# Graph attention over a dense adjacency matrix: half of the codes made by GpSimd, 12 of 64 blocks by ScalarE, exponents in place, and a tail of 6, 4 and 2 tiles

### What does this kernel compute?

```python
h = relu(layernorm(x))                                  # 8192 x 64
s1 = (h @ W) @ a[:64];  s2 = (entity @ W) @ a[64:]
scores = s1[:, None] + s2[None, :]
e = where(scores > 0, scores, 0.2 * scores)
e = where(adj > 0, e, -9e15)
weighted = softmax(e, axis=1) @ entity
out = x + elu(weighted + h)
```

### Which lines change?

- The groups are 4, six times 8, and then 6, 4 and 2 tiles (ten groups instead of nine). A group's columns are no longer a multiple of 512, so helpers cut each half to its width.
- `expo` and `sumsT` are gone: VectorE writes the exponent into the slot of `weights`, ScalarE takes Exp in place, in a ring of 5 slots instead of 4; the sums go through a free part of `u_rows`.
- Three adjacency buffers instead of two, and codes are made two chunks ahead instead of one.
- From the second group on, the codes of every second tile are made by GpSimd, as min(adj, 1) written as bytes (0 or 1), not by Sign (so the shifts of these tiles get another sign, scale and edge value, kept in `edge_byte` and `edge_sign`; the row work has one more small operation).
- 12 of 64 blocks skip VectorE instead of 6, in all but the last three groups.
- GpSimd's finishing of a group is cut into ten parts, placed among its codes.

```diff
-    SIZES = [4] + [8] * 7 + [4]
+    SIZES = [4] + [8] * 6 + [6, 4, 2]
...
-    NA, NZ, NW = 2, 2, 4
+    NA, NW = 3, 5
+    AHEAD = 2
...
-    ON_ACT = (9, 19, 29, 39, 49, 59)
+    ON_ACT = tuple(2 * n + 1 for n in range(32) if n % 8 in (1, 3, 5))
...
-        expo = sb("expo", [P, NZ, GR])
         weights = sb("weights", [P, NW, GR])
-        sumsT = sb("sumsT", [P, GR])
...
         def on_act(s):
-            return s // NJ < NG - 2 and s % NJ in ON_ACT
+            return s // NJ < NG - 3 and s % NJ in ON_ACT
...
+        def on_pool(q):
+            return chunks[q][0] > 0 and chunks[q][2] % 2 == 1
...
+            def make_code(q):
+                g, c, k = chunk_of(q)
+                pool.wait_ge(adj_here[q % NA], 16 * (q // NA + 1))
+                old = NC * g + c - RING
+                if old >= 0:
+                    pool.wait_ge(masked, JC * (old + 1))
+                else:
+                    pool.wait_ge(ln_step, 5)
+                pool.tensor_scalar(codes[:, code_slot(g, c), k, :].bitcast(U8), adj_buf[:, q % NA, :], 1.0, 0.0,
+                                   ALU.min, ALU.max).then_inc(pool_coded, 1)
...
+            PLACES = {4: 0, 8: 1, 12: 2, 16: 3, 32: 4, 40: 5, 44: 6, 48: 7, 52: 8, 58: 9}
+            for q in range(first_chunk[1], NQ):
+                pool.wait_ge(maxed, q - 1)
+                if on_pool(q):
+                    make_code(q)
+                for s in range(steps_by(q - 1), steps_by(q)):
+                    if s // NJ == 0 and s % NJ == 0:
+                        load_rows(0)
+                    if s // NJ > 0 and s % NJ in PLACES:
+                        finish(s // NJ - 1, PLACES[s % NJ])
+                        if PLACES[s % NJ] == 9:
+                            load_rows(s // NJ)
...
-                if last_user[s] is not None:
-                    act.wait_ge(summed, summed_by[last_user[s]])
                 if on_act(s):
+                    if last_user[s] is not None:
+                        act.wait_ge(summed, summed_by[last_user[s]])
...
-                    nc.scalar.activation(weights[:, n, cols], expo[:, dve_count[s] % NZ, 0:w], ACT.Exp,
+                    nc.scalar.activation(weights[:, n, cols], weights[:, n, cols], ACT.Exp,
                                          bias=s2_cols[:, j:j + 1]).then_inc(weights_ready, 1)
...
-            make_code(0)
+            for q in range(AHEAD):
+                make_code(q)
             for q in range(NQ):
-                if q + 1 < NQ:
-                    make_code(q + 1)
+                if q + AHEAD < NQ and not on_pool(q + AHEAD):
+                    make_code(q + AHEAD)
...
-                if dve_count[s] >= NZ:
-                    dve.wait_ge(weights_ready, on_dve[dve_count[s] - NZ] + 1)
-                dve.scalar_tensor_tensor(out=expo[:, dve_count[s] % NZ, 0:w], in0=u_rows[:, g % 2, 0:w],
+                n, cols = weight_slot(s)
+                if last_user[s] is not None:
+                    dve.wait_ge(summed, summed_by[last_user[s]])
+                dve.scalar_tensor_tensor(out=weights[:, n, cols], in0=u_rows[:, g % 2, 0:w],
                                          scalar=v_cols[:, j:j + 1], in1=masked_ps[:, s % 2, 0:w],
                                          op0=ALU.max, op1=ALU.add).then_inc(exponent_ready, 1)
```

More of the change, by code:

```diff
@@ L37, in graph_attention_kernel @@
     TINY = 1e-30
-    EDGE_BYTE, BARE_BYTE = 184.0, 56.0
-    SPREAD = 32.0
-    ON_ACT = (9, 19, 29, 39, 49, 59)
+    MINUS_BYTE = 184.0
+    UNIT = 2.0 ** -9
+    SPREAD = 0.25
+    ON_ACT = tuple(2 * n + 1 for n in range(32) if n % 8 in (1, 3, 5))
     PARTS = 4
@@ L93, in graph_attention_kernel @@
         code_max = sb("code_max", [P, GT])
+        edge_byte = sb("edge_byte", [P, GT + 4])
+        edge_sign = sb("edge_sign", [P, GT + 4])
+        row_gap = sb("row_gap", [P, GT])
         row_max = sb("row_max", [P, GT])
@@ L140, in graph_attention_kernel @@
         consts_ready = sem("consts_ready")
-        coded, maxed, row_step, shifts_ready = sem("coded"), sem("maxed"), sem("row_step"), sem("shifts_ready")
+        act_coded, pool_coded, edges_ready = sem("act_coded"), sem("pool_coded"), sem("edges_ready")
+        maxed, row_step, shifts_ready = sem("maxed"), sem("row_step"), sem("shifts_ready")
         u_done, u_copied = sem("u_done"), sem("u_copied")
@@ L154, in graph_attention_kernel @@
         S2_STEPS = 2 * PARTS + 2
-        ROW_STEPS = 6
-        HALVES = [n // FT for n in SIZES]
+        ROW_STEPS = 7
+        HALVES = [-(-n // FT) for n in SIZES]
         ROUNDS = [h + 1 for h in HALVES]
@@ L176, in width, with half, half_tiles @@
             return SIZES[g] * P
+        def half(g, h):
+            return slice(h * BANK, min((h + 1) * BANK, width(g)))
+        def half_tiles(g, h):
+            return range(h * FT, min((h + 1) * FT, SIZES[g]))
         def weight_slot(s):
@@ L188, in graph_attention_kernel @@
             n, cols = weight_slot(s)
-            spots = [(n, b) for b in range(cols.start // BANK, cols.stop // BANK)]
+            spots = [(n, b) for b in range(cols.start // BANK, -(-cols.stop // BANK))]
             last_user.append(max([users[b] for b in spots if b in users], default=None))
@@ L205, in graph_attention_kernel, with await_code @@
         act_steps = [s for s in range(NS) if on_act(s)]
+        def on_pool(q):
+            return chunks[q][0] > 0 and chunks[q][2] % 2 == 1
+        pool_chunks = [q for q in range(NQ) if on_pool(q)]
+        act_chunks = [q for q in range(NQ) if not on_pool(q)]
+        def await_code(engine, q):
+            if on_pool(q):
+                engine.wait_ge(pool_coded, pool_chunks.index(q) + 1)
+            else:
+                engine.wait_ge(act_coded, act_chunks.index(q) + 1)
         def chunk_of(q):
@@ L235, in _ @@
                 if q >= NA:
-                    sp.wait_ge(coded, q - NA + 1)
+                    await_code(sp, q - NA)
                 sp.dma_start(adj_buf[:, q % NA, :],
@@ L247, in _ @@
             pool.memset(ones[:, :], 1.0).then_inc(ones_ready, 1)
+            pool.memset(edge_byte[:, :], MINUS_BYTE).then_inc(edges_ready, 1)
+            pool.memset(edge_sign[:, :], 1.0).then_inc(edges_ready, 1)
+            pool.wait_ge(edges_ready, 2)
+            for k in range(1, GT, 2):
+                pool.memset(edge_byte[:, k:k + 1], 1.0).then_inc(edges_ready, 1)
+                pool.memset(edge_sign[:, k:k + 1], -1.0 / UNIT).then_inc(edges_ready, 1)
             def wide(ap, g):
@@ L251, in wide, with load_rows, finish @@
                     "p (t o) -> p t o", o=1).to_broadcast([P, SIZES[g], F])
-            pool.wait_ge(ent_sum_copied, 1)
-            pool.wait_ge(ln_step, 5)
-            for g in range(NG):
+            def make_code(q):
[4 more added lines that the diff above has]
+                    pool.wait_ge(masked, JC * (old + 1))
+                else:
+                    pool.wait_ge(ln_step, 5)
+                pool.tensor_scalar(codes[:, code_slot(g, c), k, :].bitcast(U8), adj_buf[:, q % NA, :], 1.0, 0.0,
+                                   ALU.min, ALU.max).then_inc(pool_coded, 1)
+            def load_rows(g):
+                rows = slice(first_tile[g] * P, first_tile[g + 1] * P)
+                if g > 0:
+                    pool.wait_ge(res_step, 3 * g)
+                pool.dma_start(x_tile[:, 0:SIZES[g], :],
+                               x[rows, :].rearrange("(t p) f -> p t f", p=P)).then_inc(x_here, 16)
+            def finish(g, part):
                 n = SIZES[g]
@@ L258, in _ @@
                 h, neg, xs = h_tile[:, 0:n, :], neg_tile[:, 0:n, :], x_tile[:, 0:n, :]
[L259 to L269, removed]
@@ L297, in _ @@
-                pool.wait_ge(out_step, g + 1)
-                pool.dma_start(out[rows, :].rearrange("(t p) f -> p t f", p=P),
-                               h).then_inc(stored, 16)
+                if part == 0:
+                    if g == 0:
+                        pool.wait_ge(ent_sum_copied, 1)
+                        pool.wait_ge(ln_step, 5)
+                    pool.wait_ge(row_step, ROW_STEPS * (g + 1))
+                    if g > 0:
+                        pool.wait_ge(turn_taken, first_round[g])
+                    pool.tensor_tensor(bare_sums[:, 0:n, :],
+                                       ent_sum[:, :].rearrange("p (o f) -> p o f", o=1).to_broadcast([P, n, FA]),
+                                       row_bare[:, g % 2, 0:n].rearrange("p (t o) -> p t o", o=1
+                                                                         ).to_broadcast([P, n, FA]),
+                                       ALU.mult).then_inc(bare_ready, 1)
+                elif part == 1:
+                    pool.wait_ge(x_here, 16 * (g + 1))
+                    if g > 0:
+                        pool.wait_ge(stored, 16 * g)
+                    pool.tensor_tensor(h, xs, wide(rstd, g), ALU.mult).then_inc(h_step, 1)
+                elif part == 2:
```

(86 more changed lines are left out.)

37 lines of the change are left out of this document (6 added, 31 removed).

### What did one profiled run look like?

One profiled execution on the slowest core, in us unless ns is written; L12 is line 12 of the kernel. 1 busy time (PEld: TensorE's weight loads), 2 busy tenths in 40 slices (PEclk: granted clock), 3 DMA queues, 4 the chain that ended last, 5 costly groups with the idle time before them and its releaser, 6 DMA issues.

```text
span 1337.5 us, 21944 instructions
## 1 busy us (share of the span) xinstructions
PE 1100.6 (82%) x8724; PEld 445.4 (33%) x8766; DVE 1227.0 (92%) x1229; ACT 1146.5 (86%) x1073; POOL 142.7 (11%) x107
## 2 busy tenths in 40 slices
PE   2507677889888898989888998989888988999996
PEld 1402222333333333333333333333333333433331
DVE  6979999999999999999999999999999999988663
ACT  5859998999899998999899998999899998787663
POOL 0010000020000400041000400041000400030021
PEclk9858998999999999999999999999999999999998
DMA  9588886676665766666666766666666764341000
GB/s 252 192 303 295 296 301 227 226 248 229 219 233 210 252 233 221 222 236 234 217 241 206 252 222 219 228 233 241 220 230 216 243 225 152 126 142 64 1 13 4
DMA packets 55030, 278.25 MB, mean 208 GB/s; under 512 B 21136, under 2 KB 21136, under 8 KB 22160
## 3 DMA queue, kind: packets, MB, share of 16 engines
q1 hardware_dynamic: 53616, 272.66, 58.4%
q0 software_dynamic: 1312, 4.20, 1.0%
HBM read 274.74 MB, written 2.10 MB: 207 GB/s over the span
## 4 chain that ended last, share of the span: by engine, by line
ACT 37%; issue 22%; DVE 20%; PE 16%; DMA 4%; POOL 0%; DVEq 0%; ACTq 0%; another core or an unknown queue 0%; SPq 0%; POOLq 0%
ACT weights L356 20%; DVE expo L572 14%; ACT codes L342 10%; PE acc L754 8%; PE dens L766 5%; DMA adj_buf<-in_adj 3%; DVE dump L535 3%; PE masked_ps L738 3%; ACT masked_ps L365 3%; ACT codes L310 1%; DVE chunk_max L535 1%; ACT weights L352 1%; ACT s_rows L316 1%; ACT sumsT L377 1%; PE aux L707 0%
## 5 line engine op out<-in xcount | busy, mean ns | idle before, releaser
L356 ACT ACTIVATE weights<-expo,s_cols 128x1024 f32<-128x1024 f32 (+1 forms) x534 | 551.2, 1048 | 136.0 <-DVE expo L572 123.4
L572 DVE SCALAR_TENSOR_TENSOR expo<-u_rows,v_cols,masked_ps 128x1024 f32<-128x1024 f32 (+1 forms) x534 | 596.3, 1155 | 46.0 <-PE masked_ps L738 43.5
L535 DVE CUSTOM_DVE_ANT_0 dump<-s_rows,codes 128x2048 uint8<-128x2048 bf16 x256 | 590.9, 2308 | 37.6 <-ACT codes L342 37.0
L754 PE MATMUL acc<-weights,ent 128*64 128x512 f32 x2048 | 508.7, 612 | 85.9 <-ACT weights L356 70.5
L342 ACT ACTIVATE codes<-adj_buf 128x2048 fp8e4<-128x2048 int32 x256 | 485.4, 1897 | 18.4 <-DMA adj_buf<-in_adj 18.4
L738 PE MATMUL masked_ps<-shifts,codes 128*128 128x128 bf16 x4096 | 296.9, 221 | 86.0 <-ACT weights L352 39.9
L738 PEld LDWEIGHTS masked_ps<-shifts,codes 128*128 128x128 fp8e4 x4096 | 233.9, 98 | 316.5 <-DVE expo L572 176.3
L766 PE MATMUL dens<-weights,ones 128*32 128x512 f32 x2048 | 275.8, 611 | 0.0
L754 PEld LDWEIGHTS acc<-weights,ent 128*64 128x64 f32 x2048 | 122.6, 136 | 263.8 <-issue 143.2
L281 POOL TENSOR_TENSOR h_tile<-h_tile,full_sums 128x512 f32<-128x512 f32 (+1 forms) x9 | 21.1, 2349 | 939.9 <-DVE full_sums L610 939.9
L766 PEld LDWEIGHTS dens<-weights,ones 128*32 128x32 f32 x2048 | 40.5, 108 | 211.0 <-issue 211.0
(11 more groups left out here) (95 smaller groups left out, 296.3 us busy)
## 6 DMA issues: line engine op xcount, KB each, us to landing
adj_buf<-in_adj SPq DMA_DIRECT2D x256, 1024.0 KB, 4.7
ent<-in_L_gnn_entity_embs SPq DMA_DIRECT2D x4, 512.0 KB, 6.7
codes<-in_x SPq DMA_DIRECT2D x4, 512.0 KB, 8.5
x_tile<-in_x POOLq DMA_DIRECT2D x7, 256.0 KB, 5.9
out<-h_tile POOLq DMA_DIRECT2D x7, 256.0 KB, 6.0
x_tile<-in_x POOLq DMA_DIRECT2D x2, 128.0 KB, 4.2
out<-h_tile POOLq DMA_DIRECT2D x2, 128.0 KB, 3.3
a_sb<-in_L_gnn_a SPq DMA_DIRECT2D x2, 0.2 KB, 2.3
```

The lines of the kernel that those rows point to most:

```text
L356: nc.scalar.activation(weights[:, n, cols], expo[:, dve_count[s] % NZ, 0:w], ACT.Exp, bias=s2_cols[:, j:j + 1]).then_inc(weights_ready, 1)
L535: dve.tensor_tensor_reduce(out=dump[:, :], in0=s2_rows[:, c * CH:(c + 1) * CH], in1=codes[:, code_slot(g, c), k, :].bitcast(U8), scale=1.0 ...
L572: dve.scalar_tensor_tensor(out=expo[:, dve_count[s] % NZ, 0:w], in0=u_rows[:, g % 2, 0:w], scalar=v_cols[:, j:j + 1], in1=masked_ps[:, s % ...
L754: pe.matmul(acc[odd * F:(odd + 1) * F, h * BANK:(h + 1) * BANK], ent[:, j + odd, 0:F], weights[:, n, cols.start + h * BANK:cols.start + (h ...
```

### What were the times without the change?

| | before |
|---|---|
| time, median of 3 runs | 1341.11 us |
| profiled execution, its own time / span | 1339.23 us / 1337.5 us |
| TensorE busy | 1100.6 us (82%) |
| VectorE busy | 1227.0 us (92%) |
| ScalarE busy | 1146.5 us (86%) |
| GpSimd busy | 142.7 us (11%) |
| DMA | 278.25 MB, mean 208 GB/s |
| granted TensorE clock, mean | 0.97 |

### What happened to the run time?

Run time went up by 4.9%.

The kernel became slower: 1406.59 us (median of 4 runs, 1405.5 to 1408.72) against 1340.9 us before, a ratio of 1.0491 with a 95% interval of 1.0473 to 1.0509. The profiled execution has a span of 1405.4 us.

A forecast was written before the change was run, and what follows sets the result against it. VectorE was taken to set the pace before, TensorE after. 1341 - 10 (five full groups) - 4 (first group) + 7 (tail) gave about 1334 us, put at 1336 for collisions, range 1302 to 1372.

The forecast's parts named there:

- The pace moves from VectorE to TensorE: Steady stretch: VectorE's need falls to about 139 us, TensorE's 145 us binds, group at 148 us, 2 us saved in each.
- the 6 us: Full groups: TensorE's time for turning sums, about 6 us of the 145 us a group.
- not the bound: Full groups: ScalarE loses 16 codes of 1.9 us, which frees an engine that didn't set the pace.
- The tail gives 7 us back: Tail: groups of 8, 6, 4 and 2 tiles take about 372 us, against 365 for the last 8, 8 and 4.
- The first group gains 4 us: First group, four tiles: about 4 us saved, beside 2 us in each of five full groups.
- A code on GpSimd takes about 1.9 us: GpSimd's codes: about 1.9 us each, fitting beside two exponents of VectorE (2.4 us).
- The rival that was named: Chunk maxima held by running GpSimd operations: 0.73 us on 16 codes, 12 us a group, about 1370 us; slower overall 0.41.
- VectorE's saved wait for codes: Full groups: VectorE loses most of its wait for ScalarE's codes, 14.5 us over four groups, 3.6 each.

### Why was the prediction wrong?

The forecast was 1336 us within 1302 to 1372; the measured time is 1406.59 us, 65.7 us slower than before. The main cause is the split of the tail: the last 20 tiles took 40.6 us more of the span, and with the old group sizes alone put back the kernel took 1368.19 us, 38.4 us less. The second is a stall of TensorE at the blocks done by ScalarE, which the order of work on ScalarE makes: the five full groups took 23.4 us more, and with the new sizes kept, but ScalarE's code put behind the Exps that TensorE waits for (and TensorE's denominators moved into the wait), the kernel took 1357.65 us, 48.9 us less. The two together are more than 65.7 us, since the reordering does more than undo a loss: the full group falls below what it was before the change (145.8 against 149.3 us). The two terms of the sum, tail and full groups, missed by about 33 us each.

1. *The pace moves from VectorE to TensorE, at 148 us a full group, 2 us below before.* The move was right; the failed step is the price of the stop at each block by ScalarE, and what was taken to set it. The five full groups took 154.0 us on average, 4.7 us above before: +23.4 us where -10 was forecast. The sum gave TensorE 145 us: 32 pairs of blocks at 3.86 us, 12 times 1.3 us for a stop of 0.82 us and 0.45 us of clearing, and 6 us for turning sums. Measured over 600 us, TensorE waited 48.4 us for the Exp of blocks by ScalarE at 46 of them, 1.05 us each, and clearing took 0.60 us a block (28.0 us for 47); for 12 blocks both together are 4.6 us a group more. Another 20.3 us of the 600, 5.2 us a group, went into waits before sums, for copied denominators and for weights, of which the 6 us can hold only a part. More important, the stop was taken for a property of the two PSUM buffers. Its length was not: filled with 1.0 us of other work it stayed at 42.1 us; with the code out of the way as well it fell to 9.9 us, and the full group to 145.8 us. ScalarE had been set aside as "not the bound". At 71% busy it still stood in the chain that sets the pace, since its order put 1.9 us of work that nobody waited for ahead of work that TensorE waited for. The kernel before has that order too, at 6 blocks a group instead of 12.

2. *The tail gives 7 us back (372 against 365 us for the last 20 tiles).* It took 40.6 us more (422.9 against 382.3, from the start of the group's `shifts` to the end). Both ends of the forecast are low, that of the kernel before by 17 us against its own trace read so, but the failed step is that narrow groups were priced nearly by their columns. If 145 of the 372 us are the eight-tile group, 227 are left for twelve tiles, 18.9 us a tile against 18.1. Measured, a tile took 19.2, 19.1, 21.0 and 35.4 us in the groups of 8, 6, 4 and 2 (153.9, 114.5, 83.8 and 70.7 us a group). Making the group of eight one of six saved 14.8 us; ending on groups of 4 and 2 instead of 4 cost 51.4. Each group runs 64 blocks whatever its width, its operations have a fixed part, and between them stands the round of mask, exponent, Exp and sum. In the tail an exponent of 256 columns took 0.48 us and one of 512 took 0.74: half the width is two thirds of the price. And in the group of 2, four exponents took 1.78 us, and then VectorE waited 1.17 us for masks.

3. *The first group gains 4 us.* It lost 5.4 us in the profiled run (2 in the run with the old group sizes, whose first group is the same). Between two maxima there is room of 1.3 us for a code of GpSimd of 1.89 us, so the maximum that follows is held. With the old sizes and 6 blocks by ScalarE the first group took 122.3 us with GpSimd's codes and 110.1 us with all codes on ScalarE, 4.1 us below before: the gain was there, and GpSimd's codes took more than it.

4. *A code on GpSimd takes about 1.9 us.* Right: 1.892 us.

5. *The rival that was named: a GpSimd operation still running holds back a chunk maximum.* The mechanism is shown, and it is not the main cause here. In the full groups of the changed kernel TensorE is slower still (the maxima there take 2.310 us on average, 2.311 before), and these groups fell to 145.8 us with GpSimd's codes left as they are. It comes out where VectorE sets the pace: with the old sizes and 6 blocks by ScalarE the kernel took 1360.19 us with GpSimd's codes and 1313.83 us with all codes on ScalarE, 46 us apart (to about 3 us, since they ran on two chips). The forecast priced it at 12 us a full group; there it was 4.7 us (151.6 against 146.9). Its 1370 us don't follow from its terms either: 12 us on the 139 us that it gave VectorE is 151, 3 us a group above the forecast of 148, or 15 us in all. The Trainium skill, "SBUF — State Buffer", section "Who interferes with whom", says that a VectorE instruction with two inputs in SBUF contends with a GpSimd instruction that reads SBUF, and that this contention is an exclusive lock. The traces agree: beside a running GpSimd operation a maximum took 3.13 us where its neighbour took 2.28, while the exponents, with one input in PSUM, kept their mean of 1.27 to 1.28 us.

6. *VectorE's saved wait for codes* was counted at 3.6 us a full group, and it is real. With the group sizes, the 6 blocks and ScalarE's codes of before, what is left of the change (codes two chunks ahead, a third buffer, exponents in place, GpSimd's finishing in parts) made the kernel 1.9% faster than before (ratio 0.9810, 0.9789 to 0.9830) and a full group 2.4 us shorter (146.9 against 149.3). In the changed kernel the other terms covered it.

### What carries over to other kernels?

Before moving work off an engine by its busy share, look at what stands in its queue ahead of the operation that the pacing engine waits for: moving 1.9 us of work that isn't urgent behind two Exps (with a small reordering on TensorE) was worth 49 us here, while ScalarE's 150 us less of busy time had left the kernel slower than before. A pipeline of many short steps pays per step, so price a narrower group by the measured time of narrow operations and by its number of rounds, not by its columns: here the last two tiles as a group of their own took 35 us a tile, where a full group takes 19. Work handed to GpSimd beside VectorE is only free where it fits between VectorE's operations on two SBUF operands: compare the gap, in every stage, with all that GpSimd does in it, not with the new operation alone.

### What did the runs show of the hardware that was not expected?

An operation on 8 columns can cost nearly as much as one on 2048 if it meets GpSimd: `row_gap` took 1.80 us beside GpSimd's codes, a chunk maximum 2.28 us by itself, and without the codes `row_gap` mostly took 0.16 us. And the two limits of this kernel hide each other: with twelve blocks by ScalarE the maxima were on average not longer than before in the steady stretch (2.310 us), where VectorE also waited for TensorE; with six they grew to 2.426 us, and the full group fell by only 2.4 us.
